# A two-layer graph network: the second layer's own products are made ahead of its edge loop, and its scatters add

## The edit

All 49 own products of layer 2 are made between the first layer's batch norm and the second edge loop. For each chunk, SyncE loads the rows of `h1_tab`, TensorE turns them, ScalarE applies scale, bias and relu, TensorE multiplies by `root`, VectorE copies the product out of PSUM, and ScalarE's queue stores it into `acc[1]` as the initial row of the table. The table is no longer filled with zeros during the first edge loop. The scatters of layer 2 add to the table, with a bounds check that skips indices above the last node, and the first of them waits until all products are stored. The 18 halves leave the edge loop, the node stage of layer 2 loads and turns only `acc[1]`, six chunks deep, and the gathers of layer 2 run up to 24 groups ahead.

```diff
...
-    LEAD, LAST_LEAD = (20, 9), 7
+    LEAD, LAST_LEAD = (20, 24), 7
...
-    RING = (HB, 9)
+    RING = (HB, HB + 4)
+    IN = SLOTS + 2
...
-    OWN_FIRST = [3 * i + 2 for i in range(9)]
...
+        def acc_at(l, c):
+
+            if l == 0:
+                return ac[:, c % SLOTS, :, :]
+            s = c % IN
+            return ac[:, s, :, :] if s < SLOTS else ht[:, s - SLOTS, :].rearrange("p (c d) -> p c d", d=D)
...
+        def turn_banks(l, c):
+            return (ps_t, ps_s)[l * (c % 2)]
+
+        def own_banks(l, c):
+            return (ps_o, ps_y)[l * (c % 2)]
+
+        def sum_banks(l, c):
+            return (ps_s, ps_o, ps_y)[l * (c % 3)]
...
-                    if l == 0 and n % 3 == 0 and n // 3 < ZN:
-                        far = bass.AP(acc[1].tensor, (n // 3) * P * ZW, [[ZW, P], [1, ZW]])
-                        sp.dma_start(far, zeros[:, :]).then_inc(acc_zero[1], 16)
...
+            sp.wait_ge(hT_ps, NC)
+            for c in range(NC):
+                s = c % SLOTS
+                if c >= SLOTS:
+                    sp.wait_ge(hT_ps, turned_count(1, c - SLOTS))
+                sp.wait_ge(h1_out[s], 16 * (chunk_uses(c) if c < SLOTS else chunk_uses(NC - 1 - (NC - 1 - s) % SLOTS)))
+                table_dma(sp, xc[:, s, :, :], h1_tab, c, xc_in[s], True)
+                if c == SLOTS:
+                    for n in range(XB):
+                        edge_rows(n, 1)
+            for n in range(XB, NG):
+                edge_rows(n, 1)
+
+            sp.wait_ge(joined, 16 * 2)
+            for c in range(NC):
+                wait(sp, sT_ps, NC + c - IN + 1 if c >= IN else 0)
+                table_dma(sp, acc_at(1, c), acc[1], c, sum_in[c % IN], True)
+
...
-                        pool.wait_ge(acc_zero[1], 16 * ZN)
+                        for s in range(SLOTS):
+                            pool.wait_ge(own_out[s], 16 * len(range(s, NC, SLOTS)))
...
-                layers(lambda g, t, l: scatter(g, t, l, False))
+                layers(lambda g, t, l: scatter(g, t, l, l == 1))
...
+            def own_rows_out(c):
+                s = c % SLOTS
+                dve.wait_ge(h1_out[s], 16 * len(range(s, NC, SLOTS)))
+                wait(dve, own_out[s], 16 * (c // SLOTS))
+                for q in range(2):
+                    dve.wait_ge(own_ps, 2 * (NC + c) + q + 1)
+                    v.tensor_copy(flat(ac[:, s, q * H:q * H + H, :]), own_banks(1, c)[q][:, :]).then_inc(own_ready, 1)
+
...
+                    for c in range(NC):
+                        own_rows_out(c)
...
+            def own_rows(c, l):
+                u = turned_count(l, c) - 1
+                for q in range(2):
+                    act.wait_ge(hT_ps, u + 1)
+                    wait(act, own_ps, 2 * (u - 2) + q + 1)
+                    part_ = ht[:, u % 2, q * W4:(q + 1) * W4]
+                    if l == 0:
+                        ins = a_.activation(part_, ps_t[q][:, :], ACT.Copy)
+                    else:
+                        ins = a_.activation(part_, turn_banks(1, c)[q][:, :], ACT.Relu, scale=bn_col[:, 0, 0:1], bias=bn_col[:, 0, 1:2])
+                    ins.then_inc(hT_ready, 1)
+
+            def store_own(c):
+                s = c % SLOTS
+                act.wait_ge(own_ready, 2 * c + 2)
+                table_dma(act, ac[:, s, :, :], acc[1], c, own_out[s], False)
...
-                    if l == 1 and i >= 1 and own_half(i - 1) is not None:
-                        first_turned(own_half(i - 1))
-                    if l == 1 and i >= 3 and own_half(i - 3) is not None:
-                        first_out(own_half(i - 3))
...
+                if l == 0:
+                    act.wait_ge(bn_ready, 1)
+                    for c in range(NC + 2):
+                        if c < NC:
+                            own_rows(c, 1)
+                        if c >= 2:
+                            store_own(c - 2)
...
+            def rows_turned(c, l):
+                if l == 0 and c not in EARLY:
+                    pe.wait_ge(nh_ready, late_chunks(c) + 1)
+                else:
+                    pe.wait_ge(xc_in[place(l, c)], rows_count(l, c))
+                wait(pe, hT_ready, 2 * (turned_count(l, c) - 1 - l))
+                for j in range(CW):
+                    last = te.transpose(turn_banks(l, c)[j // H][:, (j % H) * D:(j % H + 1) * D], rows_at(l, c)[:, j, :], ident[:, :])
+                last.then_inc(hT_ps, 1)
+
+            def own_product(c, l):
+                u = turned_count(l, c) - 1
+                for q in range(2):
+                    pe.wait_ge(hT_ready, 2 * u + q + 1)
+                    if l == 0:
+                        wait(pe, sum_ready, 2 * (c - 1) + q + 1)
+                    else:
+                        wait(pe, own_ready, 2 * (c - 2) + q + 1)
+                    for j in range(H):
+                        k = (q * H + j) * D
+                        last = te.matmul(own_banks(l, c)[q][:, j * D:(j + 1) * D], ht[:, u % 2, k:k + D], root_sb[:, l * D:(l + 1) * D],
+                                         start=True, stop=True)
+                    last.then_inc(own_ps, 1)
+
+            def sums_turned(c, l):
+                if l == 0:
+                    pe.wait_ge(sum_ready, 2 * c + 2)
+                    wait(pe, stat_read, 2 * c)
+                else:
+                    pe.wait_ge(sum_in[c % IN], 16 * (c // IN + 1))
+                    wait(pe, keep_ready, 2 * (c - 2))
+                for j in range(CW):
+                    last = te.transpose(sum_banks(l, c)[j // H][:, (j % H) * D:(j % H + 1) * D], acc_at(l, c)[:, j, :], ident[:, :])
+                last.then_inc(sT_ps, 1)
 
...
-                        if l == 1 and j == 2 and own_half(i) is not None:
-                            first_rows(own_half(i))
-                        if l == 1 and j == 2 and i >= 2 and own_half(i - 2) is not None:
-                            first_product(own_half(i - 2))
...
-                    pe.wait_ge(bnb_ready, 1)
+                    for c in range(NC + 1):
+                        if c < NC:
+                            rows_turned(c, 1)
+                        if c == 2:
+                            pe.wait_ge(bnb_ready, 1)
+                        if c >= 1:
+                            own_product(c - 1, 1)
+                    pe.wait_ge(own_ready, 2 * NC)
+                else:
+                    for c in range(NC):
+                        sums_turned(c, 1)
...
```

More of the change, by code:

```diff
@@ L92, in gnn_kernel @@
     ES = 4
[L94 to L101, removed]
+    ROWS = [c for c in range(NC) if c not in HELD]
     def early_half(g):
@@ L260, in gnn_kernel @@
         hb_from = used["arena"]
-        hb = early([P, HB, H, D])
+        hb = early([P, RING[1], H, D])
         assert flags_from + R * FE <= used["arena"]
@@ L290, in gnn_kernel @@
         assert used["arena"] <= ARENA and used["chunk"] <= 2 * SLOTS * CW * D, used
[L291 to L299, removed]
         HELD_SLOTS = [k for k in range(NG - HB, NG) if k % HB % 2 == 0 and k % HB + 1 < HB][:len(HELD)]
@@ L393, in gnn_kernel @@
         inv_ps = sem("inv_ps")
-        got = [sem(f"got{s}") for s in range(HB)]
+        got = [sem(f"got{s}") for s in range(max(RING))]
         xb_in = [sem(f"xb_in{s}") for s in range(XB)]
@@ L419, in gnn_kernel @@
         held_in = sem("held_in")
[L420 to L424, removed]
         ac_in = [sem(f"ac_in{s}") for s in range(SLOTS)]
+        own_ready = sem("own_ready")
+        own_out = [sem(f"own_out{s}") for s in range(SLOTS)]
+        sum_in = [sem(f"sum_in{s}") for s in range(IN)]
         eh_in = [sem(f"eh_in{s}") for s in range(ES)]
@@ L487, in rows_count @@
         def rows_count(l, c):
-            before = ROWS[0] if l == 1 else ROWS[0][:ROWS[0].index(c) + 1]
+            before = ROWS if l == 1 else ROWS[:ROWS.index(c) + 1]
             n = sum(16 if k in EARLY else 16 * len(row_parts(k)) for k in before if place(0, k) == place(l, c))
-            return n if l == 0 else n + 16 * (ROWS[1].index(c) // SLOTS + 1)
+            return n if l == 0 else n + 16 * (c // SLOTS + 1)
         def turned_count(l, c):
-            if l == 0:
-                return c + 1
-            return NC + sum(1 for k in ROWS[1] if k <= c)
+            return l * NC + c + 1
         def slot_uses(gg, ring):
@@ L650, in _ @@
-            sp.wait_ge(hT_ps, turned_count(1, NC - 1))
+            for n in range(NG):
+                if n >= 2:
+                    edge_rows(n, 0)
+                k = early_half(n + 2)
+                if k is not None:
+                    wait(sp, eh_out[k % ES], 16 * (k // ES))
+                    sp.dma_start(eh[:, k % ES, :, :], bass.AP(x.tensor, half_rows(k) * D, [[CW * D, P], [1, H * D]])
+                                 .rearrange("p (c d) -> p c d", d=D)).then_inc(eh_in[k % ES], 16)
+                k = early_half(n - 4)
+                if k is not None:
+                    half_out(k)
+                for i, c in enumerate(HELD):
```

(149 more changed lines are left out.)

86 lines of the change are left out of this document (13 added, 73 removed).

## What the kernel has to compute

```
m    = relu(h[src] + edge_attr)                 # one row per edge
mean = segment_mean(m, by = (type, dst))        # per type and target node
out  = sum over types r of mean[r] @ weight[r]  +  h @ root  +  bias
h    = batch_norm(out), then relu after the first layer
```

## Where the time went without the edit

| | us |
|---|---|
| median of three runs | 3153.33 |
| profiled execution, its own time | 3155.66 |
| profiled execution, span | 3153.9 |
| edge loop of layer 1 ends with its join, at | 1311 |
| node stage of layer 1 ends with its batch norm, at | 1565 |
| edge loop of layer 2, first and last product group, at | 1576 to 2811 |
| node stage of layer 2 ends with its aggregation of statistics, at | 2993 |
| last stage ends, at | 3154 |

### Profiler output for the unedited kernel

One profiled execution on the slowest core, in us unless ns is written; L12 is line 12 of the kernel. 1 busy time (PEld: TensorE's weight loads), 2 busy tenths in 40 slices (PEclk: granted clock), 3 DMA queues, 4 the chain that ended last, 5 costly groups with the idle time before them and its releaser, 6 DMA issues. The chain is left out here.

```text
span 3153.9 us, 51180 instructions
## 1 busy us (share of the span) xinstructions
PE 2527.5 (80%) x19360; PEld 2380.0 (75%) x19360; DVE 1970.9 (62%) x5168; ACT 1001.4 (32%) x2117; POOL 1586.1 (50%) x1590
## 2 busy tenths in 40 slices
PE   2388888888888888877668888888888888889855
PEld 1388887888788878777668888788788887788844
DVE  7566666666666666577756555556555565648743
ACT  0233333333333433355411211221121121126644
POOL 7466565656666666300156666666666666640000
PEclk9698999888888989899978988988889898889955
DMA  9533333333333333488622222222222222228799
GB/s 350 183 123 108 108 105 114 104 119 103 108 111 109 99 112 95 147 303 306 231 62 70 71 69 62 69 72 70 63 72 70 62 66 63 85 77 300 266 329 315
DMA packets 232917, 422.03 MB, mean 134 GB/s; under 512 B 38083, under 2 KB 143134, under 8 KB 232668
## 3 DMA queue, kind: packets, MB, share of 16 engines
q1 hardware_dynamic: 160086, 233.75, 22.6%
q0 software_dynamic: 50496, 103.39, 10.9%
q10 hardware_dynamic: 22086, 81.56, 6.5%
HBM read 248.07 MB, written 170.49 MB: 133 GB/s over the span
## 5 line engine op out<-in xcount | busy, mean ns | idle before, releaser
L1396 PE MATMUL ps_y<-arena 128*128 128x128 f32 x11032 | 1592.0, 294 | 271.9 <-issue 248.9
L1396 PEld LDWEIGHTS ps_y<-arena 128*128 128x128 f32 x11032 | 1467.9, 208 | 341.0 <-issue 320.1
L700 POOL DMA_INDIRECT acc<-arena x788 | 783.4, 994 | 737.1 <-ACT arena L1207 487.0
L1000 DVE SCALAR_TENSOR_TENSOR arena<-ps_s,arena 128x512 f32<-128x512 f32 (+1 forms) x1386 | 843.3, 680 | 390.7 <-issue 246.3
L689 POOL DMA_INDIRECT arena<-h_rows,arena x394 | 398.4, 1011 | 365.3 <-DMA h_rows<-chunk_mem 245.5
L1186 ACT ACTIVATE arena<-ps_y 128x512 f32<-128x512 f32 (+1 forms) x198 | 117.9, 595 | 1209.6 <-remote 949.8
L689 POOL DMA_INDIRECT arena<-in_x_dram,arena x394 | 399.5, 1014 | 126.5 <-issue 118.3
L1397 PE MATMUL ps_y<-arena 128*128 128x128 f32 x1576 | 333.0, 293 | 26.1 <-issue 25.6
L1012 DVE TENSOR_SCALAR arena<-arena 128x128 f32<-128x128 f32 x788 | 220.1, 352 | 110.9 <-remote 109.0
L1397 PEld LDWEIGHTS ps_y<-arena 128*128 128x128 f32 x1576 | 262.1, 207 | 33.0 <-issue 32.9
L1178 ACT ACTIVATE arena<-ps_t 128x512 f32<-128x512 f32 (+1 forms) x198 | 116.5, 588 | 413.7 <-remote 210.7
(11 more groups left out here) (184 smaller groups left out, 2109.4 us busy)
## 6 DMA issues: line engine op xcount, KB each, us to landing
chunk_mem<-acc SPq DMA_DIRECT2D x98, 512.0 KB, 4.7
arena<-in_edge_attr_dram SPq DMA_DIRECT2D x190, 256.0 KB
acc<-arena ACTq DMA_DIRECT2D x28, 896.0 KB
acc<-arena SPq DMA_DIRECT2D x28, 896.0 KB
h_rows<-chunk_mem ACTq DMA_DIRECT2D x49, 512.0 KB, 6.4
chunk_mem<-in_x_dram SPq DMA_DIRECT2D x41, 512.0 KB, 6.5
chunk_mem<-h_rows SPq DMA_DIRECT2D x40, 512.0 KB
acc<-arena POOLq DMA_INDIRECT x788
```

The source lines that it names most:

```text
L700: pool.indirect_dma_start(out=acc[l], out_offset=at(idx_t[:, t:t + 1]), in_=ob[:, gg % OB, t // NG, :], in_offset=None, **how).then_inc(sc ...
L1000: ins = v.scalar_tensor_tensor(mk[:, gg % MK, r, 0:n], ps_type[gg % 2][:, 0:n], float(r), mt[:, gg % MT, 0:n], ALU.is_equal, ALU.mult)
L1396: te.matmul(ps_y[gg % 2][:, c], mk[:, gg % MK, r, c], w_sb[l][:, r * D:(r + 1) * D], start=r == 0, stop=False)
```

## Expected

The prediction took the new stage to be bound by its loads and stores and the edge loop by TensorE; 182 - 35 - 12 - 72 = +63 us gave 3214 us, in a range of 3165 to 3265 us.

## Measured

New time over old: 1.0297, so slower.

The changed kernel took 3248.66 us, the median of eight runs (3243.26 to 3258.82), beside 3155.94 us for the kernel before in eight runs on the same chip. The ratio is 1.0297, with a 95% interval of 1.0281 to 1.0312: about 93 us slower. The forecast was 3214 us, in a range of 3165 to 3265 us.

What follows compares the result with a forecast made beforehand.

Steps and rivals of the forecast that it cites:

- The new stage: Between layer 1's batch norm and the second edge loop: 51.4 MB plus gathers at 301 to 325 GB/s, adding 182 us.
- the way to a faster end: Near 3110 us: new stage at TensorE's pace, 140 us; node stage 100 us; loop loses another 50 us of gaps.
- The gathers ahead: In the new stage before the second edge loop: 96 prefetched gathers of 64 KB add 6.3 MB to its traffic.
- The addition: Layer 2's scatters in the edge loop: adding with bounds takes GpSimd 1.38 us against 0.99 plain, expected to stay hidden.
- the way to a time above 3300 us: Second edge loop: slower still, above 3300 us, if adding scatters bring GpSimd over 13 us a group.
- The edge loop: Layer 2's loop, set by TensorE: 35 us off for the 18 halves, 12 us more for a start not awaiting gathers.
- The node stage: Layer 2's node stage after the loop: from 182 us to 110 us, 72 us less, keeping 25.7 MB of loads.
- The sum: Whole kernel: 182 - 35 - 12 - 72 = +63 us, slower; slower had a chance of 0.84.

## Review

### Why the prediction came out right in its sign and too low in its sum

The main cause of the loss is that the change puts a stage on the path that nothing else fills: 251.5 us between the first layer's batch norm and the second edge loop, where 153 us come back later. About 118 of the 251.5 us are a stall while 96 gathers are issued back to back, and the rest is TensorE's own work. The edge loop cannot return more because GpSimd, now with adding scatters, sets its pace. With the gathers paced (one for each chunk, 12 groups ahead and not 24) and the scatters plain the kernel took 3138.2 us where the changed kernel took 3249.0 us and the kernel before 3149.7 us, so taking these two costs away takes the whole of the loss away. Of the 111 us between the changed kernel and this one, the stretch of the new stage gave 115, by the traces of the two; the loop took 18 us more, as 48 of the gathers now lay in it, and the way from the join to the end of the statistics took 19 us less (the start and the last stage make up the difference).

The prediction's own reason was another: the work moved ahead costs more than it frees because every product is written to HBM and read back. The traffic with HBM did not grow, since the products take the place of the zeros and the rows of `h1_tab` are only loaded earlier. The pages of the two profiles, before and after:

```profile
HBM read 248.07 MB, written 170.49 MB: 133 GB/s over the span
...
HBM read 248.07 MB, written 170.49 MB: 129 GB/s over the span
```

Nor did the loads and stores hold the stage up by much: with the gathers paced it took 136 us, where TensorE's work alone is 130 us (49 chunks of 2.66 us). That the forecast, 3214 us, came near the 3248.7 us is in part luck, since errors of opposite sign met in it.

- **The new stage, forecast at 182 us from its bytes.** This is the step that failed. The rate was read from layer 1's node stage, 301 GB/s at a DMA share of 0.89, and taken for the limit of DMA. It is not: in its second half the new stage moved 390 GB/s and went at TensorE's pace, 2.66 us a chunk, and with the gathers paced it took 136 us in all at 413 GB/s. The DMA share stood at 1.01 and 1.03 there, so little was left of DMA either. TensorE's pace of 1.06 us of transposes and 1.79 us of products a chunk stood in the forecast, but only as the way to a faster end.
- **The gathers ahead, forecast as 6.3 MB more to move.** Their price was not bytes. While they were issued one behind the other, TensorE issued 11 matmuls in 50 us, and DMA moved 52 GB/s at a share of 0.20. One gather for each chunk cost the stage almost nothing (136 us beside 133 us with none). That the burst is the cause was shown twice: the stall vanishes when the gathers are paced, and goes along with them when they are issued after the stage. The two errors had opposite signs: a stage that DMA was thought to hold at 182 us takes about 134 us undisturbed, and the stall adds about 118. That the forecast was only 70 us too short is luck.
- **The addition, forecast as hidden.** The price was read from an adding scatter of three rows, 1.38 us; one of 128 rows takes 1.59 us, and 0.3 us of issue come on top. GpSimd, which waited 204 us for ScalarE in the loop before, then waits for nobody. With plain writes in place of adding ones the kernel took 74 us less on one and the same chip (3144.5 against 3218.7 us, both without the bounds check). The bounds check has no price: without it the scatter takes 1.593 us. The group stayed at 11.6 us (1152 / 99), under the 13 us that were named as the way to a time above 3300 us. It even lies under the 12.0 us of the loop that was forecast (1235.6 - 47 = 1189 us); the addition sets the pace because TensorE no longer needs that long (1086 us with plain writes, on a quicker chip).
- **The edge loop, forecast 47 us shorter.** It became 83 us shorter, but the last scatter is issued 22 us after the join's matmuls, against 5 us before, and so some 18 us of this are lost again before the node stage can load. With plain writes it took 1086 us on a quicker chip, on which the kernel before took 3088 us. What 18 halves, the start and the longer lead (24 groups and not nine) gave is not separated by these runs.
- **The node stage, forecast 72 us shorter.** It is 70 us shorter with that wait, and some 88 us without it: from the first load of the sums to the end of the statistics it takes 83 us, against 171 us. The mechanism fits the trace: without the own products, the chain of waits there is mostly the loads of the sums. That the size fits to 2 us is luck: the wait for the last scatters, which was not in the forecast, makes up for a stage that is quicker than forecast.
- **The sum.** +63 us was forecast and +93 us measured (3153 + 63 is 3216; the 3214 us named are 2 us below the sum). The terms were 70 us too low for the stage and 34 us too low for the returns; the start and the last stage, in which no change was forecast, differ by -4.9 and +1.5 us between the two traces.

The duration of a scatter in the profile is not the time until its rows land: the join's adding scatter is shown with 1.35 us and landed 2.5 us after its issue. The Trainium skill says what the profile's end is, on its page "Perfetto Trace Analysis", in the section "DMA Instruction — SWDGE (GPSIMD)": the moment at which GpSimd has made the last descriptor. The trace agrees in so far as the landing comes later; by that rule, the 0.59 us more of an adding scatter lie on GpSimd, ahead of the last descriptor, and not in the move of the rows, which no run here tests. On the page "DMA: Bandwidth & Descriptors", section "SWDGE vs HWDGE vs iDMA", the Trainium skill gives accumulation to GpSimd alone; here every adding scatter ran on GpSimd, and no run tried another engine.

### What to carry to other kernels

Before work is moved out of a loop into a stage ahead of it, ask what the other engines do meanwhile: here GpSimd first issued gathers while TensorE stood, then stood for 166 us while TensorE worked, so the two costs added up. A rate seen in another stage is its rate and not the limit of DMA; compare it with the pace of each engine, and with higher rates elsewhere in the trace (397 GB/s between 60 and 100 us in the kernel before, where 301 GB/s were taken for the limit). And count what an engine off the path does for each item, with its issue time, before its instruction is given more to do: GpSimd had about 10 of 12.5 us of each group taken, and 0.6 us more for each of four scatters used up the rest. The window of the kernel before that shows the higher rate (the engines' busy time, the granted clock, DMA share, GB/s):

```profile
60.00:100.00 40.00, 8.81 (x22) 3.86 (x20) 16.25 (x42) 5.58 (x12) 31.25 (x29) 0.66 1.01 397
```

### What the runs showed of the hardware that was not expected

In these runs, indirect gathers issued back to back, 1.25 us apart, slowed the other engines' issue though these waited for no semaphore that the profile shows. It was already there in the kernel before, whose second edge loop begins beside a burst of 36 gathers that ends near 1603 us. Timeline of TensorE there:

```profile
1597.43 0.37 PE L1396 MATMUL ps_y<-arena 128*128 128x128 f32 x1 [2.44 <-issue]
1600.23 0.37 PE L1396 MATMUL ps_y<-arena 128*128 128x128 f32 x1 [2.43 <-issue]
1603.03 0.37 PE L1396 MATMUL ps_y<-arena 128*128 128x128 f32 x1 [2.43 <-issue]
...
1607.24 3.26 PE L1396 MATMUL ps_y<-arena 128*128 128x128 f32 x9 [0.33 <-issue]
```

The matmuls come 2.8 us apart until shortly after the last gather of the burst, and then run on. The slowing does not begin with the first gather: it set in 13 us after it in the changed kernel (1557.1 to 1569.7), 26 us in the kernel before and 27 us where the gathers came after the stage. In the changed kernel, right after TensorE had stood for 21 us in the midst of the burst, eight matmuls ran in 2.07 us, and then they came singly again:

```profile
1651.99 2.07 PE L1422 MATMUL ps_y<-root_sb,ht 128*128 128x128 f32 x8 [21.47 <-issue]
1656.75 0.37 PE L1422 MATMUL ps_y<-root_sb,ht 128*128 128x128 f32 x1 [2.69 <-issue]
```

ScalarE was hit too: in the changed kernel the third chunk's activation began at 1584.6 us, 17 us after the transposes that it reads had ended, and 18.2 us of its wait are put down to "issue". The 16 DMA engines were not full, since their share was 0.20 in that stretch. The Trainium skill says on its page "DMA: Bandwidth & Descriptors", section "Issuing engines are not separate DMA queues", that DMAs started by ScalarE, SyncE or GpSimd all run on the same 16 engines; that alone does not explain the stall, as 413 GB/s ran beside paced gathers. What is held up, and at what spacing of gathers it begins, stays open. In the changed kernel's edge loop, where GpSimd is just as full but gathers alternate with adding scatters of 1.59 us, the product matmuls show no such gaps (0.2 us of waiting in all from 1830 to 3000 us). TensorE's "issue" there, 167 us in 75 waits, stands before the sums by target node, whose banks ScalarE empties.
